# Attention stage: float32r up projections, one place per pair for side work, norms and row preparation on ScalarE

## What was changed

- The up projections use float32r operands: the weights are kept as a float32r value in the upper 64 rows and the remainder in the lower 64, the latents as a value and a remainder, and each projection is two matmuls where it was three in bf16.
- TensorE, VectorE, ScalarE and GpSimd have new orders within a pair. On TensorE the transposes of a step now come one step later relative to the scores, and the last step's transposes go into the next pair.
- Side work of TensorE has one place in each pair, before the last transposes, and uses the bank of the up projections (M_BANK); `freed` waits in the next pair until its result is out.
- The two norms before the down projection, the normed rows for the last layer, and three copies out of PSUM move from VectorE to ScalarE. The second layer norm takes its scale from the first one's statistics by ten small GpSimd operations, in place of a second pass over the data.
- VectorE's routing of a finished batch is cut into seven parts, spread over the pairs of the next batch and the one after; the staging buffer for these rows and the latent values have two copies.

```diff
-        wsp = sb("wsp", [P, 3, 2, PAIRS, P], BF16)
-        parts = sb("parts", [P, 3, SEQ], BF16)
-        stack = sb("stack", [P, 2, 2, SEQ], BF16)
+        wr = sb("wr", [P, 2, PAIRS, P], F32R)
+        parts = sb("parts", [P, 2, SEQ], F32R)
+        stack = sb("stack", [P, 2, 2, SEQ], F32R)
...
-        ckv = sb("ckv", [P, GT, LAT])
+        ckv = sb("ckv", [P, 2, GT, LAT])
...
-                        sp.dma_start(stack[o * LAT:(o + 1) * LAT, z, :, :], parts[own, 1 - o:3 - o, :]
+                        sp.dma_start(stack[o * LAT:(o + 1) * LAT, z, :, :].bitcast(F32), parts[own, :, :].bitcast(F32)
...
+            def l_rsqrt(n):
+                def then(ins):
+                    ins.then_inc(l_pool, 1)
+                    done[0] += 1
+                    pool.wait_ge(l_pool, n * 8 + done[0])
+                done = [0]
+                g = nc.gpsimd
+                pool.wait_ge(l_var, n + 1)
+                then(g.tensor_scalar(veps[:, 1, :], mv[:, 1, :, 1], LN_EPS, None, ALU.add))
+                then(g.tensor_tensor(rst[:, 1, :], veps[:, 1, :], power[:, 0:GT], ALU.pow))
+                then(g.tensor_tensor(shift[:, 1, :], mv[:, 1, :, 0], rst[:, 1, :], ALU.mult))
+                then(g.tensor_scalar(shift[:, 1, :], shift[:, 1, :], -1.0, None, ALU.mult))
+                then(g.tensor_tensor(ratio[:, :], mv[:, 1, :, 1], rst[:, 1, :], ALU.mult))
+                then(g.tensor_tensor(ratio[:, :], ratio[:, :], rst[:, 1, :], ALU.mult))
+                then(g.tensor_scalar(ratio[:, :], ratio[:, :], LN_EPS, None, ALU.add))
+                then(g.tensor_tensor(ratio[:, :], ratio[:, :], power[:, 0:GT], ALU.pow))
...
+            for n in range(STEPS):
+                c, b = n % PAIRS, n // PAIRS
+                if n >= 1:
+                    pool.wait_ge(a_s, n * 4)
+                if n + 1 < STEPS:
+                    rotate(n + 1, (n + 1) % 2)
+                if c == 1 and b > 0:
+                    rsqrt(b - 1)
+                if c == 1 and b > 1:
+                    scatter(f, b - 2, b % 2 * 2)
+                if c == 2 and b < BATCH - 1:
+                    l_rsqrt(b + 1)
...
+            def later_rows(n):
+                f, buf = ffn[1], n % 2 * 2
+                act.wait_ge(f.rs, n + 1)
+                if n >= 2:
+                    act.wait_ge(f.scat[buf], 16 * GT * (n // 2))
+                for j in range(GT):
+                    last = act.activation(stage[:, buf, j, 0:D], xt(n, j), ACT.Identity, bias=shift[:, 0, j:j + 1],
+                                          scale=rst[:, 0, j:j + 1])
+                last.then_inc(f.row, 1)
+            def x_rows(n):
+                act.copy(stage[:, n % 2 * 2, :, RESID:RW], xt(n, 0, GT).rearrange("p (t d) -> p t d", d=D)
+                         ).then_inc(ffn[1].xrow, 1)
+            def later_rows_T(n):
+                f = ffn[1]
+                act.wait_ge(f.xn_T, n + 1)
+                act.copy(xT[:, 0, :], ps[:, M_BANK, :]).then_inc(f.xnT, 1)
+            def l_norm(n):
+                for j in range(GT):
+                    last = act.activation(xa[:, j * D:(j + 1) * D], xt(n, j), ACT.Identity,
+                                          bias=shift[:, 1, j:j + 1], scale=rst[:, 1, j:j + 1])
+                last.then_inc(l_xa, 1)
+            def l_norm_again(n):
+                act.wait_ge(l_rs, n + 1)
+                for j in range(GT):
+                    last = act.activation(xh[:, j * D:(j + 1) * D], xt(n, j), ACT.Identity,
+                                          bias=shift2[:, j:j + 1], scale=rst2[:, j:j + 1])
+                last.then_inc(l_h, 1)
+            def l_hT_out(n, bank=M_BANK):
+                act.wait_ge(l_tr, n + 1)
+                act.activation(xT[:, 1, :], ps[:, bank, :], ACT.Identity, bias=lnb[:, 0:1], scale=lns[:, 0:1]
+                               ).then_inc(l_hT, 1)
+            def l_out_v(n, bank=M_BANK):
+                act.wait_ge(l_mm_v, n + 1)
+                act.copy(ckv[:, n % 2, :, :], ps[:, bank, 0:GT * LAT].rearrange("p (c r) -> p c r", r=LAT)
+                         ).then_inc(l_ckv, 1)
...
+            def pair(n):
+                par, c, b = n % 2, n % PAIRS, n // PAIRS
+                prep, route = b < BATCH - 1, b > 0
+                if n + 1 < STEPS:
+                    raw(n + 1, 0)
+                if n >= 1:
+                    evac(n - 1, 1 - par, GT - 1)
+                exps(n, par, 0)
+                if n + 1 < STEPS:
+                    raw(n + 1, 1)
+                exps(n, par, 1)
+                evac(n, par, 0)
+                if n >= 1:
+                    spread_out(n - 1)
+                if c == 2 and route:
+                    later_rows(b - 1)
+                if c == 3 and prep:
+                    l_norm_again(b + 1)
+                    l_norm(b + 1)
+                if c == 5 and route:
+                    exps_of_logits(ffn[1], b - 1)
+                evac(n, par, 1)
+                exps(n, par, 2)
+                exps(n, par, 3)
+                evac(n, par, 2)
+                if c == 2 and route:
+                    later_rows_T(b - 1)
+                if c == 3 and route:
+                    x_rows(b - 1)
+                if c == 4 and prep:
+                    l_hT_out(b + 1)
+                if c == 6 and prep:
+                    l_out_v(b + 1)
...
-                for t in range(3):
-                    last = pe.matmul(ps[:, M_BANK, :], wsp[:, t, z, c, :], stack[:, z, t // 2, :],
-                                     start=(t == 0), stop=(t == 2))
+                for t in range(2):
+                    last = pe.matmul(ps[:, M_BANK, :], wr[:, z, c, :], stack[:, z, t, :],
+                                     start=(t == 0), stop=(t == 1))
                 last.then_inc(a_up, 1)
...
+            def freed(n):
+                c, b = n % PAIRS, n // PAIRS
+                prep, route = b < BATCH - 1, b > 0
+                if c == 2 and route:
+                    pe.wait_ge(ffn[1].xnT, b)
+                if c == 3 and route:
+                    pe.wait_ge(ffn[1].logit, b)
+                if c == 4 and prep:
+                    pe.wait_ge(l_hT, b + 2)
+                if c == 5 and prep:
+                    pe.wait_ge(l_parts, b + 2)
+                if c == 6 and prep:
+                    pe.wait_ge(l_ckv, b + 2)
+                if c == 7 and route:
+                    pe.wait_ge(ffn[1].carry, b)
+            def pair(n):
+                c, b = n % PAIRS, n // PAIRS
+                prep, route = b < BATCH - 1, b > 0
+                f = ffn[1]
+                scores(n, n % 2, 0)
+                if n >= 1:
+                    freed(n - 1)
+                if n + 1 < STEPS:
+                    up(n + 1, 0)
+                if n >= 1:
+                    turn(n - 1, GT - 1)
+                if n + 1 < STEPS:
+                    up(n + 1, 1)
+                scores(n, n % 2, 1)
+                if n >= 1:
+                    values(n - 1, 1)
+                turn(n, 0)
+                if n >= 1:
+                    spread(n - 1, n + 1 < STEPS)
+                scores(n, n % 2, 2)
+                turn(n, 1)
+                if n >= 1:
+                    project(n - 1)
+                scores(n, n % 2, 3)
+                values(n, 0)
+                if n >= 1:
+                    pe.wait_ge(a_add, n + 2)
+                if c == 2 and route:
+                    rows_T(f, b - 1, (b - 1) % 2 * 2, M_BANK)
+                if c == 3 and route:
+                    gate(f, b - 1, 0, M_BANK)
+                if c == 4 and prep:
+                    l_turn(b + 1, M_BANK)
+                if c == 5 and prep:
+                    l_down(b + 1, M_BANK)
+                if c == 6 and prep:
+                    l_down_v(b + 1, M_BANK)
+                if c == 7 and route:
+                    count(f, b - 1, M_BANK)
+                turn(n, 2)
...
+            def l_out(n, bank=M_BANK):
                 dve.wait_ge(l_mm, n + 1)
-                then(V.tensor_copy(parts[:, 1, :], ps[:, bank, :]))
-                V.tensor_tensor(lat[:, :], ps[:, bank, :], parts[:, 1, :], ALU.subtract).then_inc(l_lat, 1)
-                dve.wait_ge(l_lat, n + 1)
-                then(V.tensor_copy(parts[:, 0, :], lat[:, :]))
-                V.tensor_tensor(parts[:, 2, :], lat[:, :], parts[:, 0, :], ALU.subtract).then_inc(l_parts, 1)
-            def l_out_v(n, bank):
-                dve.wait_ge(l_mm_v, n + 1)
-                V.tensor_copy(ckv[:, :, :], ps[:, bank, 0:GT * LAT].rearrange("p (c r) -> p c r", r=LAT)
-                              ).then_inc(l_ckv, 1)
-            def rows_out_T(f, n, bank):
-                dve.wait_ge(f.xn_T, n + 1)
-                V.tensor_copy(xT[:, 0, :], ps[:, bank, :]).then_inc(f.xnT, 1)
+                V.tensor_copy(parts[:, 0, :], ps[:, bank, :]).then_inc(l_part, 1)
+                dve.wait_ge(l_part, n + 1)
```

(188 more changed lines are left out.)

277 lines of the change are left out of this document (78 added, 199 removed).

## The program it belongs to

```python
x = x + 0.5 * ffn(layernorm(x), ...)
x = x + attn(layernorm(x), ...)
x = x + 0.5 * ffn(layernorm(x), ...)

def attn(x, ...):                       # 16 heads of 64, latent width 64
    h = layernorm(x) * ln_scale + ln_bias
    c_q, c_kv = h @ w_down_q.T, h @ w_down_kv.T
    q, k, v = c_q @ w_up_q.T, c_kv @ w_up_k.T, c_kv @ w_up_v.T   # per head
    q, k = rope(q), rope(k)
    p = softmax(q @ k.T / 8)
    return (p @ v) @ w_out.T + x

def ffn(x, ...):                        # 8 experts, top 1, capacity 1280 rows each
    probs = softmax(x @ gate_w.T + gate_b)
    # each row goes to a slot of its best expert, if one is left
    # out = (relu(row @ w1[e] + b1[e]) @ w2[e] + b2[e]) * top_prob
```

## Baseline

| | |
|---|---|
| time before, median of 3 runs | 2645.87 us (2643.04 to 2646.24) |
| the profiled execution, own time | 2637.72 us |
| the profiled execution, span | 2635.9 us |
| busy TensorE matmul (PE) | 2340.9 us, 89% of the span |
| busy TensorE weight load (PEld) | 1451.6 us, 55% |
| busy VectorE (DVE) | 1751.0 us, 66% |
| busy ScalarE (ACT) | 1346.3 us, 51% |
| busy GpSimd (POOL) | 1332.5 us, 51% |
| mean granted TensorE clock | 0.975 |

### Its profile

The page is one execution under the profiler, slowest core; times in us unless marked ns, Lnnn a source line. Parts: engine busy times, 40 slices in busy tenths (PEclk is TensorE's granted clock), DMA queues, the critical chain, the costliest instruction groups (busy, mean ns, idle before and its releaser), DMA issues.

```text
span 2635.9 us, 44344 instructions
## 1 busy us (share of the span) xinstructions
PE 2340.9 (89%) x15137; PEld 1451.6 (55%) x15264; DVE 1751.0 (66%) x3575; ACT 1346.3 (51%) x3225; POOL 1332.5 (51%) x1174
## 2 busy tenths in 40 slices
PE   3499489999999999999999999999999999998697
PEld 3377345555555555555555555555555555555575
DVE  6534347777777777777777777777777777775343
ACT  3322055555555555556565656565656565655121
POOL 5634355554555555455555555454555555553254
PEclk9999789999999999999999999999999999999798
DMA  7355111111111111111111111111111111110332
GB/s 222 114 172 186 33 43 43 49 41 49 41 49 41 49 41 49 41 49 41 49 45 48 44 47 45 45 43 47 43 43 45 48 43 47 45 41 25 107 125 81
DMA packets 101909, 161.94 MB, mean 61 GB/s; under 512 B 17360, under 2 KB 40272, under 8 KB 101392
## 3 DMA queue, kind: packets, MB, share of 16 engines
q1 hardware_dynamic: 91472, 136.20, 15.5%
q0 software_dynamic: 10240, 23.22, 2.6%
HBM read 36.38 MB, written 47.48 MB: 32 GB/s over the span
## 4 chain that ended last, share of the span: by engine, by line
PE 65%; DVE 17%; ACT 7%; issue 5%; POOL 2%; DMA 2%; SPq 1%; POOLq 0%; ACTq 0%; DVEq 0%
PE ps L805 16%; PE ps L776 13%; PE ps L789 12%; DVE negmax L1161 8%; ACT probs L551 6%; PE ps L696 6%; PE ps L709 5%; PE ps L825 4%; PE ps L765 2%; PE ps L818 2%; DVE xa L972 1%; POOL slot_rows L403 1%; DVE stage L972 1%; DVE bst L955 1%; DVE arena L1168 1%
## 5 line engine op out<-in xcount | busy, mean ns | idle before, releaser
L1161 DVE TENSOR_REDUCE negmax<-ps 128x2 f32<-128x1024 f32 x512 | 625.9, 1222 | 373.5 <-PE ps L776 373.5
L551 ACT ACTIVATE probs<-ps,negmax 128x512 f32<-128x512 f32 x1024 | 694.9, 685 | 140.4 <-DVE negmax L1161 114.5
L789 PEld LDWEIGHTS ps<-ident,probs 128*128 128x128 f32 x4096 | 438.8, 141 | 449.1 <-issue 447.9
L559 ACT COPY arena<-ps 128x512 f32<-128x512 f32 x512 | 299.8, 585 | 733.6 <-PE ps L789 733.6
L425 POOL TENSOR_TENSOR qk<-rope_t,rope 128x512 f32<-128x512 f32 x256 | 330.2, 1290 | 616.4 <-ACT rope_t L544 616.4
L789 PE MATMUL ps<-ident,probs 128*128 128x128 f32 x4096 | 552.4, 278 | 50.3 <-ACT probs L551 47.4
L776 PE MATMUL ps<-qk 64*128 64x512 f32 x2048 | 580.5, 643 | 9.5 <-POOL qk L433 9.5
L805 PE MATMUL ps<-arena,ckv 128*64 128x256 f32 x4096 | 510.4, 392 | 0.9 <-DVE arena L1168 0.9
L429 POOL TENSOR_TENSOR rope_t<-rope_t,rope 128x512 f32<-128x512 f32 x256 | 326.2, 1274 | 170.7 <-DMA rope_t<-rope_t 169.9
L1168 DVE COPY arena<-ps 128x512 f32<-128x512 f32 x512 | 350.5, 685 | 27.6 <-PE ps L789 14.9
L805 PEld LDWEIGHTS ps<-arena,ckv 128*64 128x64 f32 x4096 | 275.8, 139 | 154.6 <-issue 30.7
(11 more groups left out here) (108 smaller groups left out, 2030.1 us busy)
## 6 DMA issues: line engine op xcount, KB each, us to landing
rope_t<-rope_t SPq DMA_DIRECT2D x512, 128.0 KB, 2.1
slot_rows<-zeros SPq DMA_DIRECT2D x8, 1290.0 KB, 8.9
arena<-slot_rows SPq DMA_DIRECT2D x16, 516.0 KB, 5.2
stack<-parts SPq DMA_DIRECT2D x64, 128.0 KB, 2.4
slot_rows<-zeros SPq DMA_DIRECT2D x1, 5200.0 KB, 18.4
arena<-slot_rows SPq DMA_DIRECT2D x16, 260.0 KB, 5.1
expert_rows<-zeros SPq DMA_DIRECT2D x16, 256.0 KB
w1s<-in_w SPq DMA_DIRECT2D x16, 256.0 KB, 4.1
```

What stands on the lines that cost most here:

```text
L551: act.activation(probs[:, v % 2 * 2 + h, :], ps[:, S_BANK + v % 2 * 2 + h, :], ACT.Exp, bias=negmax[:, v % 2, h:h + 1], accum_out=den[:, p ...
L559: act.copy(pT[:, par, 0, :, v * P:(v + 1) * P], ps[:, T_BANK, :].rearrange("p (c q) -> p c q", c=GT)).then_inc(a_pTa, 1)
L789: last = pe.transpose(ps[:, T_BANK + h, c * P:(c + 1) * P], probs[:, v % 2 * 2 + h, c * P:(c + 1) * P], ident[:, :])
L1161: nc.vector.tensor_reduce(negmax[:, v % 2, :], ps[:, S_BANK + v % 2 * 2:S_BANK + v % 2 * 2 + 2, :], AX, ALU.max, negate=True).then_inc(a_m ...
```

## Timing with the edit

Run time went down by 3.7%.

The changed kernel takes 2541.41 us (median of 4 runs, 2540.59 to 2541.8) against 2644.45 us before: a ratio of 0.9628, 95% interval 0.9612 to 0.9644. It is 103 us faster. The profiled execution took 2541.8 us, its span is 2540.0 us, and the mean granted TensorE clock is 0.974, against 0.975 before.

What follows compares the result with a forecast made beforehand. The prediction took TensorE to bound the attention stage: 2646 us less 60 for up projections, less 75 for waits, plus 20 for new waits on the shared bank, gave 2531 us. It predicted 2530 us, range 2485 to 2590.

Steps and rivals of the forecast that it cites:

- TensorE sets the pace: Attention stage: TensorE bounds each pair, 15.05 us nearly all matmul; VectorE and ScalarE matter only where TensorE waits for them.
- Up projections, 60 us: Up projections on TensorE: one of three matmuls goes, 0.47 us for each of 128 pairs, 60 us saved.
- Waits, 75 of 105 us back, and 20 us of new ones: TensorE's waits on probabilities, oT and x: 75 of 105 us won back; sharing one PSUM bank adds 20 us.
- the six places: Places per batch where the next up projection waits for a side result's copy out of the shared bank, 0.2 us each.
- The routing chain is split and no longer holds VectorE: VectorE before the product oT: the new order splits the routing chain that held it, part of the 75 us won back.
- The norms fit into ScalarE's slack: Norms moved from VectorE to ScalarE: they fit into ScalarE's slack, with no time added in the sum.
- The rival, float32r at the float32 rate: Up projections: two float32r matmuls take 2.26 us against 0.81, +371 us, ending near 2,960 us; slower was given 0.11.

## Afterwards

### Why the prediction was right in its time and wrong in its parts

The forecast was 2530 us, and 2541.41 us were measured, inside the range of 2485 to 2590. The main cause is that TensorE waits less in the attention stage: its idle time over the span fell by 65.2 us and its busy time by 30.7 us. Between 480 and 2300 us its named waits were 99.3 us in 111 pairs (40.5 on probabilities, 37.9 on the product oT, 20.9 on others) and are 51.1 us in 117. The two largest of before, in this stretch:

```profile
PE ps L789 <- ACT probs L551: 40.5, 127, 0.9
PE ps L825 <- DVE oT L1190: 37.9, 14, 3.4
```

The fall in waiting comes from the new orders, the cut routing and the new places of side work taken together, and neither from float32r nor from the norms on ScalarE alone. With all of the change but float32r TensorE's idle time was already 228.2 us, against 295.0 before and 229.8 with float32r. Float32r alone in the old order took 0.9995 of the time before, the norms on ScalarE alone in the old order 1.0039.

That the sum met the time is in part luck. It counted on 60 us from float32r and on 55 from waiting. Measured were 17 us for float32r, and 79 us for the rest of the change (the changed kernel with bf16 up projections took 2558.82 us, 0.9697 of before). One term was too large by 43 us, the other too small by 24.

**TensorE sets the pace.** This step failed for the old order. A pair there took 15.05 us, nearly all matmul, and I read that as a pair that ends on TensorE. With float32r alone the busy time of TensorE fell from 2340.9 to 2318.5 us and the time stayed: the wait on the probabilities rose from 40.5 to 80.6 us (between 480 and 2300 us). The old pair ended on the way from a score step over maximum and exponentials to its transposes. In the kernel before (one of the three up matmuls at 1041.85 is missing from the trace):

```profile
1040.71 1.09 PE L789 MATMUL ps<-ident,probs 128*128 128x128 f32 x8
1041.85 0.59 PE L765 MATMUL ps<-stack,wsp 128*128 128x512 bf16 x2
1042.38 1.13 PE L776 MATMUL ps<-qk 64*128 64x512 f32 x4
1043.73 1.06 PE L789 MATMUL ps<-ident,probs 128*128 128x128 f32 x8 [0.23 <-ACT probs L551]
```

It is 3.0 us from the end of a score step at 1040.71 to its transposes at 1043.73, with 2.8 us of TensorE work to fill it. With float32r alone there are 2.6 us of work, and the wait in the same place was 0.41 us: 3.0 us again. The sign was in the waits on the probabilities: 127 in 111 pairs, none above 0.9 us. A short wait that comes every time marked a latency that set the end, and what was cut beside it came back as waiting. In the new order TensorE does set the pace: there bf16 put back made it busy for 20.1 us more and cost 17.4 us.

**Up projections, 60 us.** Mis-sized: two float32r matmuls in place of three bf16 ones were to save a third of the projections' time. In the new order, putting bf16 back cost 17.4 us. I divided the busy column by three, as if a float32r matmul took as long as a bf16 one. Taken from start to the start of what follows, three bf16 matmuls hold TensorE for 0.66 and 0.75 us and two float32r ones for 0.57 and 0.66 us: 0.18 us per pair, 23 us in all. The loads of weights beside them take 188 ns against 98; that these keep float32r from the full third is argued, not shown.

**Waits, 75 of 105 us back, and 20 us of new ones.** Right in sum, 55 us net against 65.2 us of idle time, but not in its parts. The old waits went whole: none on probabilities, oT or x is left between 480 and 2300 us. The new ones came to 51.1 us there, not 20: 16.0 us on side work in the bank of the up projections, all at one of the six places, 31.4 us on a stop told of below, and 3.7 us on a copy. The wait on the probabilities went as said, since up projections and values now stand between a score step and its transposes: with the first half of the pair arranged nearly as before it came back, 40.5 us. The kernel then took 2546.05 us, 49.6 us more than one with the new arrangement that like it has no stop on VectorE's routing. Against the changed kernel it cost only 5 us, as that stop went at the same time.

**The routing chain is split and no longer holds VectorE.** Failed in part, and this is where about 45 us of the possible gain went. The stop of 2.7 us ahead of the output projection is gone, but the piece with seven operations on 128x4 elements still took 4.8 us ahead of a copy that the transposes need, and TensorE stood 2.4 us once per batch, 31.4 us. With that piece moved behind the add into x, later in the same pair, the kernel took 2496.48 us. The profile calls this stop issue and names no releaser; VectorE's timeline names it.

**The norms fit into ScalarE's slack.** Right: no wait on probabilities is left in the changed kernel. But the move is worth only 12 us, or 17 by the ratios to the kernel before: with the norms and the normed rows on VectorE behind the fourth maximum of the pair the kernel took 2553.38 us. Ahead of the third maximum they cost 119 us. So the place weighs more than the engine.

**The rival, float32r at the float32 rate,** did not come: two matmuls of 512 columns show 0.73 us, not 2.26. It was also priced too high. The down projection in the kernel before, a full-height float32 matmul of 512 columns that the trace records as two, held TensorE for 0.86 us (from 560.99 to 561.85 us), where I had counted 1.13.

The description of the change ahead of the forecast has one error: in both orders the transposes of a step follow the next step's scores, and those of the last step stand in the next pair. What is new is what stands between, the up projections and the values.

Not settled: the arrangement within the pair (about 50 us, by an indirect comparison), float32r (17) and the norms (12) leave some 24 of the 103 us for the cut routing and the new places of side work, net of the stop that came with them. This takes the parts to add up, which no run shows; the stop appears only where the new arrangement and this place of the seven operations meet. The remainder was not run alone.

### What to carry to other kernels

A short wait that returns in every round of a loop can say that a latency sets the pace, even where the engine is 94% busy, as TensorE was here: fill that gap with work of the same engine before making its instructions shorter. Cut side work so that no piece stands ahead of a copy that the pacing engine needs, and look for the place at which the engine beside it is idle; the same seven operations cost 4.8 or 1.3 us here. Where a stop bears no releaser, read the timelines of the other engines up to its end.

### What the hardware showed that I had not expected

VectorE was held up beside GpSimd. Four scalings of 128x128 elements took 3.04 us while GpSimd was at its rotary products and 1.10 us right after they ended; a cast of 128x4 elements took 1.19 us, ending 0.03 us behind a GpSimd operation, and 0.17 us elsewhere. The Trainium skill, "SBUF — State Buffer", section "SBUF: two separate sides", says that the two engines share a pair of ports under an exclusive lock that is held for the whole instruction. The ends that fall together agree with that.

A stop of TensorE could cost more than its length. After 2.69 us of idle time in the kernel with float32r alone, the granted clock was 0.50 for the next 5.6 us, 1.2 GHz, and a block of values took 3.68 us for 1.95. After a stop of 2.54 us in the changed kernel it was 0.64 over 4.2 us, and after another of 2.54 us it was 1.00 over as long: the length of the stop alone does not settle it. The Trainium skill, "TensorE: Matmul & The Clock Gate", section "What's actually happening", says that a gate lets through 1.2 or 2.4 GHz according to how busy the engine has been recently. The lower clock behind these stops agrees with that.
